# Taking a pair's local source numbers at the head of the VectorE step instead of at its end

**Trace summary.** The page is one execution under the profiler, slowest core; times in us unless marked ns, Lnnn a source line. Parts: engine busy times, 40 slices in busy tenths (PEclk is TensorE's granted clock), DMA queues, the critical chain, the costliest instruction groups (busy, mean ns, idle before and its releaser), DMA issues. The chain is left out here.

```text
span 5181.4 us, 126182 instructions
## 1 busy us (share of the span) xinstructions
PE 4025.1 (78%) x31104; PEld 3552.1 (69%) x31105; DVE 3402.4 (66%) x14150; ACT 2396.8 (46%) x5836; POOL 3344.5 (65%) x3494
## 2 busy tenths in 40 slices
PE   5988888888688888888699777777777777777762
PEld 3766777777687778778587666666666666666662
DVE  4777777777566666666586666665666566666657
ACT  5766756667566666666444322222222222222221
POOL 2677776667666666666400477777777777777771
PEclk8999999999899999999899788888888888888875
DMA  7223244443444444444473222222222222222252
GB/s 210 60 61 72 63 127 119 117 105 70 116 119 118 118 122 118 119 116 122 130 236 111 60 54 54 54 54 54 54 54 54 54 54 54 54 54 54 54 47 33
DMA packets 715185, 453.00 MB, mean 87 GB/s; under 512 B 546215, under 2 KB 579146, under 8 KB 714781
## 3 DMA queue, kind: packets, MB, share of 16 engines
q1 hardware_dynamic: 605404, 210.14, 18.9%
q0 software_dynamic: 109664, 241.51, 17.1%
HBM read 326.90 MB, written 140.88 MB: 90 GB/s over the span
## 5 line engine op out<-in xcount | busy, mean ns | idle before, releaser
L1381 POOL DMA_INDIRECT messages<-msg,place x1708 | 1664.0, 974 | 784.1 <-issue 513.4
L1671 POOL DMA_INDIRECT xg<-x_nodes,source x1708 | 1627.5, 953 | 530.3 <-issue 517.1
L1762 PE MATMUL ps_l<-xg,ewT 128*128 128x129 f32 x3416 | 599.7, 328 | 585.3 <-DMA xg<-x_nodes,source 555.8
L1762 PEld LDWEIGHTS ps_l<-xg,ewT 128*128 128x128 f32 x3416 | 502.3, 225 | 686.6 <-issue 686.5
L1804 ACT COPY ewT<-ps_ewT 128x512 f32<-128x512 f32 x427 | 250.3, 586 | 1543.6 <-PE ps_ewT L1752 1539.5
L1101 DVE SCALAR_TENSOR_TENSOR msg<-ps_filter,meta_ring,hdst 128x128 f32<-128x128 f32 x1708 | 480.1, 344 | 487.4 <-PE ps_filter L1244 483.2
L1743 PE MATMUL ps_w<-ident,meta_l 128*128 128x128 f32 x3416 | 754.4, 349 | 8.8 <-DVE other L1699 8.8
L1743 PEld LDWEIGHTS ps_w<-ident,meta_l 128*128 128x128 f32 x3416 | 666.9, 242 | 47.9 <-DVE other L1699 9.2
L1244 PE MATMUL ps_filter<-weights,soft 128*128 128x128 f32 x3416 | 527.9, 301 | 110.8 <-DVE soft L1094 110.8
L1244 PEld LDWEIGHTS ps_filter<-weights,soft 128*128 128x128 f32 x3416 | 442.8, 202 | 218.8 <-DVE soft L1094 133.9
L1706 DVE TENSOR_REDUCE top<-ps_w 128x2 f32<-128x512 f32 x427 | 294.5, 690 | 415.6 <-PE ps_w L1744 410.6
(11 more groups left out here) (324 smaller groups left out, 6774.8 us busy)
## 6 DMA issues: line engine op xcount, KB each, us to landing
msg_in_early<-messages SPq DMA_DIRECT2D x420, 258.0 KB
msg_in_late<-messages SPq DMA_DIRECT2D x192, 258.0 KB, 2.9
messages<-msg,place POOLq DMA_INDIRECT x1708
xg<-x_nodes,source POOLq DMA_INDIRECT x1708
f_ones<-filters_by_dst SPq DMA_DIRECT2D x854, 20.0 KB
meta_ring<-meta_by_dst SPq DMA_DIRECT2D x854, 4.0 KB
meta_l<-meta_by_dst SPq DMA_DIRECT2D x854, 4.0 KB
filters_by_dst<-in_edge_attr POOLq DMA_DIRECT2D x1, 4640.0 KB, 54.6
```

Of the source, the lines that this page charges most:

```text
L1381: pool.indirect_dma_start(t.messages, bass.IndirectOffsetOnAxis(ap=place[:, u, k:k + 1], axis=0), msg[:, u, k, :], None).then_inc(scattere ...
L1671: pool.indirect_dma_start(xg[u][:, k, 0:D], None, t.x1_dram, bass.IndirectOffsetOnAxis(ap=source[u][:, k:k + 1], axis=0)).then_inc(gathere ...
L1762: last = nc.tensor.matmul(ps_sum[b][:, at:at + MSG], share[b][:, k, :], xg[u][:, k, :], start=(k % K == 0), stop=(k % K == K - 1))
```

**Timings so far.**

| | before |
|---|---|
| time, median of 3 runs (lowest to highest) | 5183.4 us (5182.38 to 5206.27) |
| the profiled execution: its time, its span | 5183.07 us, 5181.4 us |
| busy in the span: TensorE, VectorE, ScalarE, GpSimd | 78%, 66%, 46%, 65% |
| 1450 to 1550 us, steps with sums: the same | 89.66, 67.97, 62.36, 64.86 us of 100 |
| granted TensorE clock there, of full speed | 0.93 |

**Reference program.**

```python
def _L0_gnn_ref(x, f_ij, rcut_ij, idx_i, idx_j, W_in2f, W_f1, b_f1, W_f2, b_f2, W_o1, b_o1, W_o2, b_o2):
    h = x @ W_in2f
    Wij = ssp(f_ij @ W_f1 + b_f1) @ W_f2 + b_f2      # ssp: softplus minus log 2
    Wij = Wij * rcut_ij[:, None]
    x_ij = h[idx_j] * Wij
    agg = jax.ops.segment_sum(x_ij, idx_i, num_segments=h.shape[0])
    out = ssp(agg @ W_o1 + b_o1) @ W_o2 + b_o2
    return out
...
x = _layernorm(x + _L0_gnn_ref(x, edge_attr_20, edge_weight, src, dst, ...), axis=-1)
x = _layernorm(x + _L1_gnn_ref(x, edge_index, edge_weight, ...), axis=-1)
```

**Patch.** VectorE's subtraction for a pair (`locate_pair`) leaves its place behind the softplus and the additions into `sums`, and stands at the head of the same step, ahead of the rank copy, the message product, the classification of destinations and the softplus. Its waits (the pair's transfer has landed, the tile of three pairs before is free) move with it. The 0/1 matrices and the additions stay where they were, and so does the program of each other engine.

```diff
             def iteration(m, u, m0):
                 j = m * BODY
+                segment = sum_round(m0)
+                if segment is not None and u in HOST:
+                    shift, first, end = segment
+                    pair_step(m - shift, HOST[u], end, (0, lambda k, x: locate_pair(nc, dve, t, z, k, x, 0)), first=first)
                 ranking = [...]
...
                 step(j, u, N, [(LAG - 1, softplus)])
-                segment = sum_round(m0)
                 if segment is not None and u in HOST:
-                    shift, first, end = segment
-                    pair_step(m - shift, HOST[u], end, (2, lambda k, x: add_pair(nc, dve, t, z, k, x, 0)), (0, lambda k, x: locate_pair(nc, dve, t, z, k, x, 0)),
+                    pair_step(m - shift, HOST[u], end, (2, lambda k, x: add_pair(nc, dve, t, z, k, x, 0)),
                               (0, lambda k, x: classify_pair(nc, dve, t, z, k, x)), first=first)
```

**After the run.** Faster: a run takes 4.6% less time than it did.

The changed kernel takes 4954.55 us (median of 4 runs, 4948.48 to 4962.85), beside 5190.3 us for the kernel before (4 runs, 5182.38 to 5206.27). The ratio is 0.9544, with a 95% interval of 0.9517 to 0.9571: 4.6% faster, twice what was forecast and outside the range given. The profiled executions are 5183.07 us and 4960.44 us, 222.6 us apart.

The account below looks back on a forecast made before the run. No engine is full in steps with sums, TensorE nearest, its idle partly made by late ScalarE. Idle of 148 us, four fifths kept, about 118 us saved, gives 5065 us; 8 times in 10 between 5015 and 5135.

Parts of the forecast that it names:

- Direction, and what made the stall: TensorE's idle before the hdst matmuls, 1.37 us in the step shown, comes from ScalarE's late hdst copy; faster by over 0.5%: 0.86.
- The size: TensorE's idle before the hdst matmuls, 110.0 us in some 208 steps, scaled to 280 steps: 148 us, about 118 kept.
- there was room: GpSimd still has slack: it waits for messages 163.5 us of the stretch, more than would be taken from it.
- Some of it will return as other waits: Part of the 148 us returns because VectorE's own loop is nearly as long as TensorE's; four fifths kept, about 118 us.
- The clock: left in the range: A steadier TensorE may be granted a higher clock; no size given, left in the range of 5015 to 5135 us.
- The way to the other side: VectorE's early subtraction waits for its rows if transfers are 3 us slower: 98 us, gain also lost, 5280 us; slower 0.05.

**Why the direction was right and the size half.**

**The main cause.** ScalarE used to stand and wait for VectorE's subtraction, which came at the end of VectorE's step, and everything behind that wait was late: the softplus passes and the copy of hdst, which TensorE needs to have its one hdst tile back. With the subtraction at the head of the step ScalarE no longer waits (342.8 us before, between 1300 and 2550 us; 1.9 us after, between 1300 and 2250). That this is nearly all of the gain was shown by keeping the subtraction early and holding ScalarE alone back to the old moment: GpSimd's last scatter then began 17 us earlier than in the kernel before, and 225 us earlier with ScalarE free. The time of that kernel, 5209.5 us beside 5184.9 us for the kernel before and 4954.6 us for the changed one, also has some 38 us in it that the same hold costs in the windows summed after the last step. Where the 17 us come from stays open.

**Direction, and what made the stall: right.** The prediction said that TensorE's idle ahead of the hdst matmuls, which the profile calls "issue", was the wait for ScalarE's late copy. After the change that idle, 110.0 us in 84 waits, is gone; with ScalarE held back it returned, 90.5 us in 89 waits.

**The size: the step that failed.** The prediction priced the gain as that one idle, scaled to all steps with sums, 110.0 x 280 / 208 = 148 us, and kept four fifths, 118 us. That step failed: what the loop loses is not what TensorE loses at one place. A body with sums in fact fell from 47.6 to 41.0 us on GpSimd, 6.6 us, where the priced idle was 110.0 x 8 / 208 = 4.2 us a body and 3.4 were kept. The late ScalarE was part of a loop through several engines, and each leg can be read in the timeline of the kernel before: subtraction at 1539.44 us; ScalarE's apart, softplus and copy until 1543.01; TensorE's hdst matmuls, a pair's sum and the next filter until about 1547.6; VectorE's product, classification, softplus and sums, and the subtraction of the second pair after, at 1551.56:

```profile
1539.44 0.17 DVE L873 TENSOR_TENSOR local_src_early<-msg_in_early,first_src 128x8 f32<-128x8 f32 x1
...
1546.48 1.16 PE L1244 MATMUL ps_filter<-weights,soft 128*128 128x128 f32 x8
...
1547.68 1.13 DVE L1101 SCALAR_TENSOR_TENSOR msg<-ps_filter,meta_ring,hdst 128x128 f32<-128x128 f32 x4 [1.99 <-PE ps_filter L1244]
...
1551.56 0.17 DVE L873 TENSOR_TENSOR local_src_early<-msg_in_early,first_src 128x8 f32<-128x8 f32 x1
```

That is 12.1 us for two steps, 48 us for eight, as the body measured. TensorE's idle in one place is only where the loop touched TensorE. It touched VectorE too, which waited 296.8 us for the filter product between 1300 and 2550 us before, and 17.6 us between 1300 and 2250 us after:

```profile
DVE msg L1101 <- PE ps_filter L1244: 296.8, 125, 4.5
```

What it is worth to take a leg out of the loop is how much faster the whole can then run, up to the next limit.

**The next limit was in the same rows.** The prediction used GpSimd's wait for messages, 163.5 us in 208 steps, only to say that there was room. GpSimd loses next to no time otherwise: its scatters follow each other at 1.27 us. So that wait was about the most that a faster loop could win: 163.5 x 280 / 208 = 220 us, which gives 4963 us; the kernel took 4954.6. It won all of it only because the other engines' bodies also fell below GpSimd's: VectorE's to 39.4 us, and TensorE's busy time to 38.1. Over the whole run the wait went from 270.8 to 54.4 us. That GpSimd is now what holds was shown by adding 0.30 us to its step: the changed kernel grew by 129.8 us, as all 427 steps would (128), the kernel before by 55.4 us, near what its 147 steps without sums would (44). In the last 200 steps with sums the changed kernel grew by 60.2 us and the kernel before by 2.6. That TensorE isn't, though it is busy 97% of the time in these steps, was shown by taking a third of its hdst matmuls away: 4966.2 us, no gain.

**"Some of it will return as other waits": wrong.** Nothing had to be given back to VectorE's own loop: VectorE's body of 39.4 us is shorter than GpSimd's 40.7. VectorE runs ahead, up to the ring of eight steps of messages, and then waits for scatters ahead of `place` (113.3 us in the whole run, 21.6 before). The last subtraction comes 254 us earlier and the kernel ends only 223 us earlier. The difference is the backlog that GpSimd still has to work off at the end of the stage: in the kernel before its last scatter begins 44.5 us after the last subtraction, in the changed kernel 73.5 us after it.

**The clock: left in the range, and worth little alone.** It did rise in the steps with sums, 0.95 to 0.99 between 1400 and 2200 us. But with useless matmuls in the stall and the waits much as before, it was 0.98 and the kernel only 0.26% faster (15 us in 25 of the 35 bodies). Half of the fall in TensorE's time per body is faster matmuls (busy 0.879 x 47.8 = 42.0 us before, 0.968 x 39.4 = 38.1 after), yet the clock by itself shortened next to nothing. Together with the early start it may have counted: the 42.0 us of the old clock lie above GpSimd's 40.7, so at that clock TensorE could have held a body up by 1.3 us, an estimated 46 us in 35 bodies. The early start without the regained clock was not tried.

**The way to the other side: the wait came, the loss didn't.** As the strongest way to a loss the prediction named a new wait, of the early subtraction for its rows to land, 98 us in 70 waits. It came: 88.1 us in 98 waits over the run. It cost nothing that can be seen, since VectorE was ahead of GpSimd. That this wait would do harm if GpSimd were faster is argued, not tried.

**What to carry to other kernels.**

When a wait is taken out of a loop through several engines, don't price it by the idle of the engine where it shows; ask which engine has no loss but waiting for this loop, and take its wait for the loop as the most that is to be had, because its back-to-back pace is the next floor; then ask whether every other engine's own work for a body is shorter than that pace. A small instruction that another engine waits for belongs ahead of the long work in an in-order stream, wherever its own inputs are ready. To learn whether an engine bounds a stage, slow it by a known amount in both kernels and count the steps that pay.

**What the runs showed of the hardware that was not expected.**

TensorE's clock fell to its lower level after stalls of about a microsecond in a busy stretch. In the kernel before, an idle of 1.29 us and, one 1.02 us group later, one of 0.96 us were followed by matmuls at half speed:

```profile
1507.62 1.02 PE L1233 MATMUL ps_hdst<-h,memberT 128*128 x12 [1.29 <-issue]
1509.60 0.60 PE L1241 MATMUL ps_filter<-b_rows,ones 3*128 3x512 bf16 x1 [0.96 <-issue]
1510.13 2.08 PE L1244 MATMUL ps_filter<-weights,soft 128*128 128x128 f32 x8
...
1518.30 1.16 PE L1244 MATMUL ps_filter<-weights,soft 128*128 128x128 f32 x8
```

The same eight filter matmuls took 2.08 us and then 1.16; after idles of 1.07 and 0.50 us, near 1532 us, and after one of 1.37 us at 1543 us, they kept 1.16. The Trainium skill, page "TensorE: Matmul & The Clock Gate", section "What's actually happening", gives 1.2 GHz for an idle array and 2.4 GHz for a busy one. The trace agrees on the two levels: the granted clock was 0.50 of full speed from 1510 to 1515 us and 1.00 from 1518.3 to 1523, and the eight matmuls took 1.8 times as long at the lower.

The second of these stalls, 0.96 us in front of a step's first matmul, is also gone after the change (29.6 us of such idle in 42 waits between 1400 and 2400 us before, one of 0.3 us after between 1400 and 2200), though TensorE's register loads there are unchanged. That they are hidden as long as TensorE's queue isn't held by the hdst wait just before is my reading, and wasn't tried.

On GpSimd a memset of 0.43 us lengthened a row of scatters by only 0.30: it began with no gap behind the scatter before it, and the scatter after it came 0.16 us later, where 0.30 us lie between two scatters.
